# Sink attention with features on partitions: rotary parts in tiles of four heads, half of the softmax on ScalarE

## The chip, the cores and the metric

The kernel runs on the 8 cores of one Trainium2 chip. Each core takes 2 of the 16 sequences of 128 tokens with 256 features and runs all twelve sublayers of a four-layer decoder on them; nothing is exchanged between cores. The metric is the device time in microseconds of the slowest core. The engines are named as in the profile: PE is TensorE, DVE VectorE, ACT ScalarE, POOL GpSimd and SP SyncE.

## The reference

Only the seventh sublayer, sink attention, is touched. It is computed on the layer-normalised residual, for every sequence (s = 128 tokens, so the window of 128 masks nothing):

```python
H, HKV, D = (32, 8, 64);  SCALE = D ** (-0.25)
q = einsum('bqm,muh->bquh', hidden, Wq) + bq      # 32 heads of 64
k = einsum('bkm,mvh->bkvh', hidden, Wk) + bk      # 8 heads of 64
v = einsum('bkm,mvh->bkvh', hidden, Wv) + bv
# rotary on interleaved (even, odd) pairs: even*cos - odd*sin, odd*cos + even*sin
q = _interleaved_rope(q, cos, sin) * SCALE;  k = _interleaved_rope(k, cos, sin) * SCALE
k = repeat(k, 4, axis=2);  v = repeat(v, 4, axis=2)
scores = einsum('bquh,bkuh->buqk', q, k)
combined = concatenate([scores, sinks per head], axis=-1)   # one more logit per head
probs = softmax(combined);  attn = probs[..., :-1]
out = einsum('buqk,bkuh->bquh', attn, v)
return einsum('bquh,uhm->bqm', out, Wo) + bo
```

The result is added to the residual.

## The kernel before, in words

Every sublayer hands one program to each engine; the engines run them in their written order and meet only at semaphores. `sink_attention` (L2037 on) starts the third part of the program, behind a barrier of all engines; `context_attention` and the second experts follow. Its order of work is written out by hand as numbered steps, and each engine's program goes through the same steps.

**Pieces.** A core projects its tokens in twelve pieces of 512 columns, six for each of its two sequences (`KINDS`: k, v and four of q). In a piece the normalised features of one sequence are the stationary operand and 512 columns of the weights stream by (L2125), so the result has tokens on partitions. DVE adds the bias (L2247, or L2243 for v) and makes the cosine part and the two halves of the sine part (L2254, L2257, L2259); POOL adds the parts (L2102); PE transposes the four 128-column blocks (L2134) and ACT copies them out to `qT` or `kT` (L2200). One bank takes the pieces for the most part, a second one the odd pieces early on.

**Units.** There are eight units of eight heads: a sequence `i` and a pair of key heads `a`, with four query heads for each key head. `SLOT` gives the step in which a unit's scores are made; its probabilities are transposed two slots later (`LAG_T`), multiplied with v three slots later (`LAG_O`) and with the output weights four slots later (`LAG_Y`). Within one step PE goes through piece, transposes of a rotated piece, scores (L2145, 64 rows of the array per matmul, the two key heads on different rows and in different banks), transposes of probabilities (L2156), values (L2167) and output (L2177). For a unit, DVE takes the maximum of each head (L2268), the maximum with the sink (L2272), subtracts it (L2276 for the sink, L2278 for the scores, out of PSUM into `sm`), and PE may write the next scores after that (`moved`). ACT takes the exponential of all eight heads in one instruction (L2205) and of the sinks (L2204). One slot later DVE sums the heads (L2230), adds the sink (L2233) and inverts (L2236), and POOL multiplies the probabilities (L2108). ACT copies the transposed probabilities (L2193) and the attention output (L2209) out of PSUM.

**The end.** Units 0 to 3 belong to sequence 0 and units 4 to 7 to sequence 1, with one output bank `y_bank`. DVE adds sequence 0 to the residual at step `SLOT[3 + LAG_Y]`, starts its norm, and later, behind the split of the gate and four low halves of the next experts' weights (L390, which wait for ACT's four rounds L383, written after ACT's last step), adds sequence 1 (L2225). That add ends the sublayer. PE then keeps its clock with 12 idle matmuls (L192, 24 instructions). SP loads the weights of three later sublayers at the start of this one, and `round_select` makes ACT wait for one of them ahead of its first step.

Of the kernel before, what the change touches and what calls it, by code (L numbers as in the profile page):

```python
# [20 lines left out]
ALU = mybir.AluOpType  # L21
ACT = mybir.ActivationFunctionType
AX = mybir.AxisListType.X
# [2016 lines left out]
def sink_attention(core):  # L2040
# [5 lines left out]
    nc, HD = core.nc, 64  # L2046
    w = core.weights("L2a")
    proj = {n: w[n].rearrange("p (k n) -> p k n", k=KD) for n in "qkv"}
    wo = w["o"].rearrange("p (m n) -> p m n", m=16)
    KINDS = ["k", "v", "q0", "q1", "q2", "q3"]  # L2050
    NK = len(KINDS)
    NP, NU = 2 * NK, 8
    ROPES = [n for n in range(NP) if KINDS[n % NK] != "v"]
    NR = len(ROPES)
    LAG_X = 3
    SLOT = [6, 7, 9, 10, 12, 13, 14, 15, 16, 17, 18, 19]
    LAG_T, LAG_O, LAG_Y = 2, 3, 4
    STEPS = 20
    SM = 3
    block = core.sublayer()  # L2060
# [4 lines left out]
    raw, cos_part, sin_part, turned_in = (carve(2, 512) for _ in range(4))  # L2065
    qT, kT, v = carve(2, 16, P), carve(2, 4, P), carve(2, 512)
    sm, pT, oT = carve(SM, 2, 512), carve(2, 512), carve(2, 512)
    peak, sinks, sink_part, total = carve(2, 8), carve(32), carve(2, 8), carve(2, 8)
    p_bank, x_bank, s_bank, t_bank, o_bank, y_bank = (
        core.bank[0], core.bank[1], core.bank[2:4], core.bank[4:6], core.bank[6], core.bank[7])  # L2070


    piece_bank = lambda n: t_bank[1] if n % 2 == 1 and n < SLOT[LAG_T] else p_bank
# [4 lines left out]
    piece_made, piece_done, parts_done, roped = sem("piece_made"), sem("piece_done"), sem("parts_done"), sem("roped")  # L2078
    rope_turned, rope_done = sem("rope_turned"), sem("rope_done")
    scores_made, peaks, peak_done, moved = sem("scores_made"), sem("peaks"), sem("peak_done"), sem("moved")  # L2080
    exp_done, summed, total_done, total_inv, p_done = (
        sem("exp_done"), sem("summed"), sem("total_done"), sem("total_inv"), sem("p_done"))
# [12 lines left out]
    def _(pool):  # L2095
        for step in range(STEPS):
            if step in ROPES:
                r = ROPES.index(step)
                pool.wait_ge(parts_done, r + 1)
                if r >= 2:  # L2100
                    pool.wait_ge(rope_turned, r - 1)
                nc.gpsimd.tensor_tensor(turned_in[:, r % 2, :], cos_part[:, r % 2, :], sin_part[:, r % 2, :],  # L2102
                                        ALU.add).then_inc(roped, 1)
            if step in SLOT[:NU]:
                u = SLOT.index(step)
# [6 lines left out]
    def _(pe):  # L2112
        n_tensor(pe)
        pe.wait_ge(s["features_done"], B)
        pe.wait_ge(core.weights_loaded["L2a"], 16)
        for step in range(STEPS):
            if step < NP:
                n, i, kind = step, step // NK, KINDS[step % NK]
                rhs = proj["q"][:, :, 512 * int(kind[1]):512 * int(kind[1]) + 512] if kind[0] == "q" else proj[kind]
                if n >= SLOT[LAG_T]:  # L2120
                    pe.wait_ge(piece_done, n)
                elif n >= 2:
                    pe.wait_ge(piece_done, n - 1)
                for k in range(KD):
                    last = nc.tensor.matmul(piece_bank(n)[:, :], xcur[:, k, i * P:(i + 1) * P], rhs[:, k, :],  # L2125
                                            start=(k == 0), stop=(k == KD - 1))
                last.then_inc(piece_made, 1)
            if step - LAG_X in ROPES:
                r = ROPES.index(step - LAG_X)
                pe.wait_ge(roped, r + 1)  # L2130
                if r:
                    pe.wait_ge(rope_done, r)
# [3 lines left out]
                last.then_inc(rope_turned, 1)  # L2136
# [852 lines left out]
```

## Time and profile before

| | |
|---|---|
| median of 3 runs | 621.8 us (619.85 to 626.38) |
| profiled execution | 618.59 us |
| its span, slowest core (core 3) | 616.8 us; the cores have 612.5 to 616.8 us |
| mean granted clock, core 3 | 0.967 |
| busy share of the span | PE 88%, PEld 73%, DVE 64%, ACT 53%, POOL 42% |
| sink attention, core 3 | from the barrier at 418.4 us to its last add at 506.4 us |
| its weights | 6800 KB in one load, 23.4 us to landing, issued a sublayer ahead |

A row of a timeline gives the start in us from the span's start, how long the merged instructions took, engine, source line, operation, and in brackets how long the engine had been idle and what released it. The ends of matmuls are modelled and those of neighbours overlap, so the step from one group's start to the next is the better measure of what a group costs. A row of the groups gives the busy time and the mean of one instruction, then the idle time just before the group. A float32 matmul appears as two instructions.

### The profile page before, as it was taken

To read this page: it belongs to the slowest core of one execution; us is meant where nothing else is said; L and a number is where in the kernel's file an instruction comes from. 1 tells how busy PE (TensorE), PEld (TensorE's weight loads), DVE (VectorE), ACT (ScalarE), POOL (GpSimd) and SP (SyncE) were. 2 spreads that over 40 slices of the span, in tenths; PEclk is the share of its full clock that TensorE was granted. 3 is DMA by queue.
4 is the path that set the end of the run, shared out by engine and by line. 5 is a ranking of instruction groups with operands and counts; after the bars stand their busy time and mean duration, and the time that the engine had idled before them with its cause. 6 is when DMAs were issued, how large, how long until landed. Compare 5 with 4: busy or idle time off the path is not lost. (4 is left out here: it accounts for less than half of the span.)

```text
span 616.8 us, 10769 instructions; the slowest of 8 cores (612.5 to 616.8 us)
## 1 busy us (share of the span) xinstructions
PE 541.7 (88%) x3820; PEld 451.7 (73%) x3820; DVE 394.4 (64%) x1042; ACT 326.7 (53%) x727; POOL 261.2 (42%) x234
## 2 busy tenths in 40 slices
PE   3999987898799889998879998899768898999997
PEld 2999974555599779995447798785345567789997
DVE  2578756999455456676784743336998846675554
ACT  5877733997665465543346564421224442446663
POOL 2556534010458244412785844323334220135883
PEclk9999997898899999999989999899899998998999
DMA  8990008400191380005000002915000009800000
GB/s 235 330 294 3 2 1 262 166 1 2 54 314 54 105 313 2 2 1 217 24 1 2 1 1 69 340 47 209 13 0 1 1 8 327 297 1 1 2 2 18
DMA packets 4085, 57.35 MB, mean 93 GB/s; under 512 B 576, under 2 KB 832, under 8 KB 1856
## 3 DMA queue, kind: packets, MB, share of 16 engines
q1 hardware_dynamic: 4032, 56.66, 27.4%
q8 instruction: 31, 0.51, 0.3%
q14 instruction: 22, 0.18, 0.1%
HBM read 56.40 MB, written 0.26 MB: 92 GB/s over the span
## 5 line engine op out<-in xcount | busy, mean ns | idle before, releaser
L390 POOL TENSOR_TENSOR exact_parts<-arena,exact_parts 128x768 fp32r<-128x768 f32 x37 | 68.3, 1850 | 31.0 <-PE bank L1205 23.6
L383 ACT ACTIVATE exact_parts<-arena 128x768 fp32r<-128x768 f32 (+1 forms) x43 | 34.6, 825 | 28.2 <-PE bank L1205 25.8
L251 POOL TENSOR_TENSOR norm_sb<-norm_sb,half_sb 128x1 f32<-128x1 f32 x24 | 13.7, 581 | 83.7 <-DVE norm_sb L216 42.1
L192 PE MATMUL bank<-const_sb 128*128 128x128 f32 x300 | 39.3, 287 | 5.7 <-DMA const_sb<-in_const 4.1
L192 PEld LDWEIGHTS bank<-const_sb 128*128 128x128 f32 x300 | 38.0, 202 | 6.5 <-DMA const_sb<-in_const 4.1
L1170 PE MATMUL bank<-exact_parts 128*128 128x256 f32 x156 | 41.8, 289 | 0.0
L1171 PE MATMUL bank<-exact_parts 128*128 128x256 f32 x156 | 41.6, 287 | 0.0
L1271 DVE TENSOR_TENSOR exact_parts<-bank,exact_parts 128x256 fp32r<-128x256 f32 x39 | 16.5, 424 | 31.6 <-ACT exact_parts L1231 31.6
L490 PE MATMUL bank<-exact_parts 128*128 128x256 f32 x96 | 26.7, 298 | 6.2 <-ACT exact_parts L589 6.2
L1176 PE MATMUL bank<-exact_parts 128*128 128x256 f32 x156 | 32.1, 288 | 0.0
L917 ACT ACTIVATE arena<-arena 128x256 f32<-128x256 f32 x64 | 29.0, 504 | 5.3 <-DVE arena L984 5.3
L1171 PEld LDWEIGHTS bank<-exact_parts 128*128 128x128 f32 x156 | 30.6, 196 | 0.0
L1170 PEld LDWEIGHTS bank<-exact_parts 128*128 128x128 f32 x156 | 30.6, 196 | 0.0
L2108 POOL TENSOR_TENSOR arena<-arena 128x1024 f32<-128x1024 f32 x8 | 15.2, 1900 | 36.1 <-DVE arena L2236 36.1
L456 POOL TENSOR_TENSOR exact_parts<-arena,exact_parts 128x512 fp32r<-128x512 f32 x16 | 23.5, 1466 | 11.1 <-ACT exact_parts L589 11.1
L1474 POOL TENSOR_TENSOR exact_parts<-arena,exact_parts 128x768 fp32r<-128x768 f32 x8 | 16.2, 2028 | 27.9 <-ACT exact_parts L1605 27.9
L849 PE MATMUL bank<-const_sb,arena 128*128 128x128 f32 x128 | 21.2, 296 | 6.9 <-ACT arena L910 5.2
L984 DVE CUSTOM_DVE_ANT_0 arena<-arena 128x256 f32<-128x256 f32 x64 | 26.7, 454 | 0.0
L2125 PE MATMUL bank<-arena,xn_features 128*128 128x512 f32 x48 | 24.1, 640 | 2.2 <-DVE arena L2247 1.6
L491 PE MATMUL bank<-exact_parts 128*128 128x256 f32 x96 | 25.7, 288 | 0.0
L755 POOL TENSOR_TENSOR arena<-ctx_features,arena 128x256 f32<-128x256 f32 x8 | 6.0, 758 | 45.6 <-PE bank L863 44.4
L642 DVE TENSOR_TENSOR exact_parts<-arena,exact_parts 128x768 fp32r<-128x768 f32 x16 | 21.9, 1368 | 4.8 <-ACT exact_parts L589 4.8
(404 smaller groups left out, 1831.3 us busy)
## 6 DMA issues: line engine op xcount, KB each, us to landing
arena<-in_w_L0a SPq DMA_DIRECT2D x7, 1280.0 KB, 23.7
arena<-in_w_L3late SPq DMA_DIRECT2D x1, 8064.0 KB, 29.4
arena<-in_w_L2a SPq DMA_DIRECT2D x1, 6800.0 KB, 23.4
arena<-in_w_L1a SPq DMA_DIRECT2D x1, 6280.0 KB, 22.8
arena<-in_w_L1x SPq DMA_DIRECT2D x1, 6272.0 KB, 22.0
arena<-in_w_L0f SPq DMA_DIRECT2D x1, 6088.0 KB, 23.6
arena<-in_w_L1f SPq DMA_DIRECT2D x1, 3608.0 KB, 13.1
arena<-in_w_L3f SPq DMA_DIRECT2D x1, 1552.0 KB, 13.7
```

Source lines behind the costliest of these rows:

```text
L192: core.nc.tensor.matmul(bank[:, D:D + P], core.ident, core.ident, start=True, stop=True)
L383: self.nc.scalar.activation(exact(self.high[:, i % self.slots, :]), self.chunk(i), ACT.Copy).then_inc(self.high_done, 1)
L390: on.tensor_tensor(exact(self.low[:, i % self.low_slots, :]), self.chunk(i), self.high[:, i % self.slots, :], ALU.subtract).then_inc(self. ...
L456: nc.gpsimd.tensor_tensor(low(r, part), pairs[:, r, lo:hi], wh[:, r % SLOTS, lo:hi], ALU.subtract).then_inc(wl_vo_done, 1)
L490: nc.tensor.matmul(bank, wide(high(h // 2, part))[:, i, k, :], xh[:, k, :], start=(k == 0), stop=False)
L491: nc.tensor.matmul(bank, wide(high(h // 2, part))[:, i, k, :], xl[:, k, :], start=False, stop=False)
L917: last = nc.scalar.activation(probs[:, u % SM, half * D:(half + 1) * D], sm[:, u % SM, half * D:(half + 1) * D], ACT.Exp, bias=peak_neg[:, ...
L984: last = nc.vector.tensor_tensor_reduce(out=part, in0=part, in1=fill[:, half * D:(half + 1) * D], scale=1.0, scalar=3e38, op0=ALU.add, op1 ...
L1170: nc.tensor.matmul(banks[n], high[:, n * KD + k, :], xh[:, k, :], start=(k == 0), stop=False)
L1171: nc.tensor.matmul(banks[n], high[:, n * KD + k, :], xl[:, k, :], start=False, stop=False)
L1176: last = nc.tensor.matmul(banks[n], low[:, n * KD + k, :], xh[:, k, :], start=False, stop=(k == KD - 1))
L2125: last = nc.tensor.matmul(piece_bank(n)[:, :], xcur[:, k, i * P:(i + 1) * P], rhs[:, k, :], start=(k == 0), stop=(k == KD - 1))
```

## The change

The pieces are turned round. For q and k the weights are the stationary operand and the features of both sequences (256 columns) stream by, so the result has features on partitions. The columns of the weights are reordered on the host: a piece holds four heads, and it makes one 128-feature tile of their 32 even features each, and one of the odd features, in the two halves of a bank. There are eight q pieces, two k pieces and, as before, two v pieces; `PIECES` gives a new order, and two banks alternate. No rotated piece is transposed or copied by ACT. DVE makes the rotary parts with two instructions out of PSUM that add the bias as a scalar per partition and multiply with tables of cosines and sines (from the weights' load, no longer from the constants); POOL adds the two parts straight into `qT` or `kT`.

A head's 64 features now lie on 32 partitions in two tiles, so its scores are a sum of two matmuls with 32 rows each (even tile, odd tile). A unit is a sequence, four key heads and two query heads for each; four key heads lie on the four row quarters. The first two quarters are issued, then PE waits for its own `half_made`, then the other two follow into the same two banks. In the softmax the maximum with the sink and its negation are one instruction. The four heads of bank 0 go to ACT: four exponentials straight out of PSUM with bias and a sum each (`heads_done`). The four of bank 1 go as before, over DVE, ACT and a sum on DVE. The next scores wait for both banks. The exponential's table is loaded ahead of the steps by a small instruction. Units alternate between the two sequences, each of which has its own output bank, so both outputs end with the last two units; DVE adds sequence 0 in the last step. There are 19 steps where there were 20, and the weights' load is 1772 columns narrower.

```diff
-    KINDS = ["k", "v", "q0", "q1", "q2", "q3"]
-    SLOT = [6, 7, 9, 10, 12, 13, 14, 15, 16, 17, 18, 19]
+    PIECES = ["k0", "q0", "q1", "v0", "v1", "q2", "q3", "k1", "q4", "q5", "q6", "q7"]
+    SLOT = [4, 5, 8, 9, 11, 12, 13, 14, 15, 16, 17, 18]
+    unit = lambda u: (u % 2, u // 4, u // 2 % 2)
...
+    y_bank = [core.bank[7], core.bank[0]]
...
     @block.gpsimd
-                if r >= 2:
-                    pool.wait_ge(rope_turned, r - 1)
-                nc.gpsimd.tensor_tensor(turned_in[:, r % 2, :], cos_part[:, r % 2, :], sin_part[:, r % 2, :],
+                nc.gpsimd.tensor_tensor(out.rearrange("p e n -> p (e n)"), even_part[:, r % 2, :], odd_part[:, r % 2, :],
                                         ALU.add).then_inc(roped, 1)
-            if step in SLOT[:NU]:
+            if step in SLOT[1:NU + 1]:
...
     @block.tensor
+                    for e in range(2):
+                        for k in range(KD):
+                            last = nc.tensor.matmul(bank[:, e * N:(e + 1) * N], weights[:, k, e * P:(e + 1) * P], xcur[:, k, :],
+                                                    start=(k == 0), stop=(k == KD - 1))
...
-                for h in range(4):
-                    last = nc.tensor.transpose(x_bank[:, h * P:(h + 1) * P],
-                                               turned_in[:, r % 2, h * P:(h + 1) * P], core.ident)
...
                 if u:
+                    pe.wait_ge(heads_done, u)
                     pe.wait_ge(moved, u)
-                for m in range(4):
+                for pair in range(2):
+                    if pair:
+                        pe.wait_ge(half_made, u + 1)
                     for e in range(2):
-                        last = nc.tensor.matmul(s_bank[e][:, m * P:(m + 1) * P],
-                                                qT[e * HD:(e + 1) * HD, i, 4 * a + m, :],
-                                                kT[e * HD:(e + 1) * HD, i, a, :], start=True, stop=True)
+                        for m in range(2):
+                            for j in (2 * pair, 2 * pair + 1):
+                                lanes, slot = slice(QUAD * j, QUAD * (j + 1)), 2 * pair + m
+                                last = nc.tensor.matmul(s_bank[j % 2][:, slot * P:(slot + 1) * P],
+                                                        qT[lanes, 4 * g + 2 * half + m, e, i * P:(i + 1) * P],
+                                                        kT[lanes, g, e, i * P:(i + 1) * P],
+                                                        start=(pair == 0 and e == 0 and m == 0), stop=(e == 1), skip_group_check=True)
...
     @block.scalar
+        nc.scalar.activation(first_exp, w["sinks"][:, 0:8], ACT.Exp)
         expert.round_select(act)
...
-                nc.scalar.copy(out, fours(x_bank[:, :])).then_inc(rope_done, 1)
             if step in SLOT[:NU]:
+                act.wait_ge(peak_done, u + 1)
...
+                for m in range(4):
+                    last = nc.scalar.activation(sm[:, u % SM, 0, m * P:(m + 1) * P], s_bank[0][:, m * P:(m + 1) * P], ACT.Exp,
+                                                bias=peak_neg[:, u % 2, m:m + 1], scale=0.125,
+                                                accum_out=total[:, u % 2, m:m + 1])
+                last.then_inc(heads_done, 1)
                 act.wait_ge(moved, u + 1)
-                nc.scalar.activation(sm[:, u % SM, :, :], sm[:, u % SM, :, :], ACT.Exp, scale=0.125).then_inc(exp_done, 1)
+                nc.scalar.activation(sm[:, u % SM, 1, :], sm[:, u % SM, 1, :], ACT.Exp).then_inc(exp_done, 1)
...
     @block.vector
-                    nc.vector.tensor_tensor(raw[:, r % 2, :], piece_bank(n)[:, :], bias, ALU.add).then_inc(piece_done, 1)
-                    nc.vector.tensor_tensor(cos_part[:, r % 2, :].rearrange("p (a d) -> p a d", a=16), halves,
-                                            cos.to_broadcast([P, 16, 32]), ALU.mult)
...
+                    nc.vector.scalar_tensor_tensor(out=halves(even_part[:, r % 2, :]), in0=twice_bank(bank[:, 0:N]),
+                                                   scalar=w["bqk"][:, at:at + 1], in1=halves(cos_sin),
+                                                   op0=ALU.add, op1=ALU.mult)
+                    nc.vector.scalar_tensor_tensor(out=halves(odd_part[:, r % 2, :]), in0=twice_bank(bank[:, N:2 * N]),
+                                                   scalar=w["bqk"][:, at + 1:at + 2], in1=halves(sin_cos),
+                                                   op0=ALU.add, op1=ALU.mult).then_inc(parts_done, 1)
...
-                nc.vector.tensor_tensor(peak[:, u % 2, :], peak[:, u % 2, :], sink, ALU.max).then_inc(peak_done, 1)
+                nc.vector.scalar_tensor_tensor(out=peak_neg[:, u % 2, :], in0=peak[:, u % 2, :], scalar=-0.125,
+                                               in1=sinks_neg[:, eight], op0=ALU.mult, op1=ALU.min).then_inc(peak_done, 1)
...
-                for e in range(2):
-                    last = nc.vector.tensor_tensor(fours(sm[:, u % SM, e, :]), fours(s_bank[e][:, :]),
+                nc.vector.scalar_tensor_tensor(out=fours(sm[:, u % SM, 1, :]), in0=fours(s_bank[1][:, :]), scalar=0.125,
...
-            if step == SLOT[3 + LAG_Y]:
+            if step == STEPS - 1:
                 add_to_x(0)
```

## Rows read from the trace of the kernel before

**Rows 1.** Windows: stretch, length, busy PE, PEld, DVE, ACT, POOL; clock, DMA share, GB/s.

```profile
433.90:467.80 33.90, 22.66 (x127) 12.85 (x126) 31.94 (x58) 11.04 (x19) 12.41 (x9) 0.90 0.00 1
467.80:506.30 38.50, 34.01 (x215) 23.32 (x215) 26.01 (x50) 18.09 (x34) 11.25 (x7) 1.00 0.00 1
```

**Rows 2.** Timeline of PE, one steady unit: start, us, line, count.

```profile
474.04 1.16 PE L2145 MATMUL bank<-arena 64*128 64x128 f32 x16 [0.62 <-DVE arena L2278]
475.13 1.09 PE L2156 MATMUL bank<-const_sb,arena 128*128 128x128 f32 x8
476.15 1.08 PE L2167 MATMUL bank<-arena 128*64 128x512 f32 x4
477.16 1.99 PE L2177 MATMUL bank<-arena 128*128 128x256 f32 x8
479.04 0.63 PE L2134 MATMUL bank<-const_sb,arena 128*128 128x128 f32 x4
480.31 1.16 PE L2145 MATMUL bank<-arena 64*128 64x128 f32 x16 [0.64 <-DVE arena L2278]
```

**Rows 3.** Timeline of PE, first pieces and two places after waits.

```profile
420.36 7.13 PE L2125 MATMUL bank<-arena,xn_features 128*128 128x512 f32 x16 [0.59 <-ACT xn_features L294]
...
441.12 1.16 PE L2145 MATMUL bank<-arena 64*128 64x128 f32 x16 [3.72 <-DVE arena L2278]
...
442.21 3.51 PE L2125 MATMUL bank<-arena,xn_features 128*128 128x512 f32 x4
...
459.22 1.67 PE L2156 MATMUL bank<-const_sb,arena 128*128 128x128 f32 x8
```

**Rows 4.** Groups by line and form, DVE in 405 to 530 us; mean ns.

```profile
L2278 DVE TENSOR_TENSOR arena<-bank,arena 128x512 f32<-128x512 f32 x16 | 10.2, 680 | 0.0
...
L2268 DVE TENSOR_REDUCE arena<-bank 128x4 f32<-128x512 f32 x16 | 9.9, 661 | 0.0
...
L2230 DVE TENSOR_REDUCE arena<-arena 128x8 f32<-128x1024 f32 x8 | 9.7, 1216 | 4.3 <-ACT arena L2205 4.3
...
L2254 DVE TENSOR_TENSOR arena<-arena,const_sb 128x512 f32<-128x512 f32 x10 | 9.6, 956 | 0.3
...
L2247 DVE TENSOR_TENSOR arena<-bank,arena 128x512 f32<-128x512 f32 x10 | 6.8, 683 | 4.5 <-PE bank L2125 4.5
...
L2257 DVE SCALAR_TENSOR_TENSOR arena<-arena,const_sb 128x256 f32<-128x256 f32 x10 | 4.1, 414 | 0.0
```

**Rows 5.** Timelines of POOL and DVE, one probability multiply and the peak beside it.

```profile
476.85 1.90 POOL L2108 TENSOR_TENSOR arena<-arena 128x1024 f32<-128x1024 f32 x1 [4.18 <-DVE arena L2236]
...
477.96 0.81 DVE L2272 TENSOR_TENSOR arena<-arena 128x8 f32<-128x8 f32 x1
```

**Rows 6.** Groups by line and form, ACT in 405 to 530 us.

```profile
L2193 ACT COPY arena<-bank 128x512 f32<-128x512 f32 x16 | 8.6, 589 | 20.5 <-PE bank L2167 17.0 <-PE bank L2156 3.6
...
L2209 ACT COPY arena<-bank 128x512 f32<-128x512 f32 x8 | 4.6, 578 | 1.3 <-PE bank L2167 1.3
```

**Rows 7.** Timeline of ACT in the last attention, two neighbouring softmax rows.

```profile
545.45 0.48 ACT L2681 ACTIVATE arena<-bank,arena 128x256 f32<-128x256 f32 x1 [0.84 <-DVE arena L2694]
...
545.91 0.47 ACT L2681 ACTIVATE arena<-bank,arena 128x256 f32<-128x256 f32 x1
```

**Rows 8.** Timelines of PE, 32-row matmuls of channel attention, two and four.

```profile
120.64 0.39 PE L833 MATMUL bank<-exact_parts 32*128 32x256 f32 x2
...
120.64 0.50 PE L833 MATMUL bank<-exact_parts 32*128 32x256 f32 x4
```

**Rows 9.** Timelines of PE and DVE, the end of sink attention.

```profile
502.62 3.72 PE L2177 MATMUL bank<-arena 128*128 128x256 f32 x16
...
503.89 2.50 DVE L390 TENSOR_TENSOR exact_parts<-arena,exact_parts 128x512 fp32r<-128x512 f32 x4 [8.04 <-ACT exact_parts L383]
...
506.38 0.42 DVE L2225 TENSOR_TENSOR x_tokens<-bank,x_tokens 128x256 f32<-128x256 f32 x1
```

**Rows 10.** Timeline of ACT, its wait for the expert weights.

```profile
428.61 0.63 ACT L373 ACTIVATE exact_parts<-arena 128x512 fp32r<-128x512 f32 x1 [8.30 <-DMA arena<-in_w_L2f]
```

More of the change, by code:

```diff
@@ L2117, in _ @@
             if step < NP:
[L2118 to L2126, printed above, removed]
@@ L2127, in _ @@
[L2127 to L2136 removed]
+                n, kind, t = step, PIECES[step][0], int(PIECES[step][1])
@@ new lines, in _ @@
+                bank = piece_bank[n % 2]
+                if n >= 2:
+                    bank_read(n - 2)
+                if kind == "v":
+                    for k in range(KD):
+                        last = nc.tensor.matmul(bank[:, :], xcur[:, k, t * P:(t + 1) * P], wv[:, k, :],
+                                                start=(k == 0), stop=(k == KD - 1))
+                else:
+                    weights = (wq if kind == "q" else wk)[:, :, t, :]
+                    for e in range(2):
+                        for k in range(KD):
+                            last = nc.tensor.matmul(bank[:, e * N:(e + 1) * N], weights[:, k, e * P:(e + 1) * P], xcur[:, k, :],
+                                                    start=(k == 0), stop=(k == KD - 1))
@@ L2148, in _ @@
+                    if pair == 0:
+                        last.then_inc(half_made, 1)
                 last.then_inc(scores_made, 1)
@@ L2160, in _ @@
                 u = SLOT.index(step) - LAG_O
-                i, a = u // 4, u % 4
+                i, g, _ = unit(u)
                 pe.wait_ge(pT_done, u + 1)
+                pe.wait_ge(v_done, i + 1)
                 if u:
                     pe.wait_ge(oT_done, u)
-                for e in range(2):
-                    kv = 2 * a + e
-                    last = nc.tensor.matmul(o_bank[e * HD:(e + 1) * HD, :], v[:, i, kv * HD:(kv + 1) * HD],
-                                            pT[:, e, :], start=True, stop=True)
+                for j in range(4):
+                    kv, e, two = 4 * g + j, j % 2, slice(j // 2 * N, (j // 2 + 1) * N)
+                    last = nc.tensor.matmul(o_bank[e * HD:(e + 1) * HD, two], v[:, i, kv * HD:(kv + 1) * HD], pT[:, e, two],
+                                            start=True, stop=True)
                 last.then_inc(o_made, 1)
@@ L2171, in _ @@
                 u = SLOT.index(step) - LAG_Y
-                i, a = u // 4, u % 4
+                i, g, half = unit(u)
                 pe.wait_ge(oT_done, u + 1)
-                if a == 0 and i:
-                    pe.wait_ge(core.x_added, s["n"] + 1)
-                for m in range(4):
-                    last = nc.tensor.matmul(y_bank[:, 0:D], oT[:, u % 2, m * P:(m + 1) * P], wo[:, 4 * a + m, :],
-                                            start=(a == 0 and m == 0), stop=(a == 3 and m == 3))
-                if a == 3:
+                if u == 1:
+                    bank_read(NP - 2)
+                for c in range(4):
+                    last = nc.tensor.matmul(y_bank[i][:, 0:D], oT[:, u % 2, c * P:(c + 1) * P],
+                                            wo[:, 4 * (2 * g + c // 2) + 2 * half + c % 2, :],
+                                            start=(u < 2 and c == 0), stop=(u >= NU - 2 and c == 3), skip_group_check=True)
+                if u >= NU - 2:
                     last.then_inc(y_made, 1)
```

132 lines of the change are left out of this document (65 added, 67 removed).

## The prediction

> **What bounds the kernel now.** I read the timelines of PE and DVE through sink attention, then the windows, then the groups. In the first half (434 to 468 us) DVE is busy 31.9 of 33.9 us and PE only 22.7, with a mean granted clock of 0.90; in the second half PE has 34.0 of 38.5 at full clock [rows 1]. So the first half is DVE's. Its rotary work per q or k piece is the bias add, the cosine part and two sine halves, 683 + 956 + 414 + 414 ns (the second half costs what the first does), 2.47 us, ten times [rows 4]. In the second half units follow each other every 6.27 us, from one score group at 474.04 to the next at 480.31, and before each PE waits 0.6 us for DVE's L2278 [rows 2]. The loop there is scores, maxima, subtraction, next scores, with the sum and inversion of the previous unit in DVE's queue. PE's work in that period is 5.0 us (scores 1.09, transposes 1.02, values 1.01, output 1.88) and 0.5 us or so for a rotated piece [rows 2]. The end is DVE's add of sequence 1 at 506.38, behind the last output matmuls (from 502.62) and the four low halves (503.89, 2.50 us) [rows 9]. What follows waits for this add, so a gain there is passed on whole: the later loads are issued at the end of the sublayer and move with it.
>
> **The change, part by part, PE.** The ten groups of rotated transposes go. A piece of q or k keeps its array work (the sum of columns is the same) but as eight instructions of 256 columns like the output's: 1.88 us, or 1.78 as half of the doubled group of 3.72 less one tail of 0.16 [rows 2, 9]; four pieces took 7.13 us before, 1.74 each [rows 3]. I take 1.83. Values and output keep their columns: 1.01 and 1.88. Scores are the dear part. Each is two matmuls of 32 rows, so 32 instructions a unit instead of 16. On 64 rows the 16 ran as eight pairs in 1.09 us, so 0.11 a pair and about 0.2 for the start and end [rows 2]. That pairs also form on 32 rows is seen in channel attention: two matmuls in the 0.39 us of one, four in 0.50 [rows 8]. Eight more pairs give 1.98 us. The wait for `half_made` adds a full stop: last matmul's end (0.28 of pipeline), signal (0.1), restart (0.2), less the 0.11 of an unbroken step, about 0.45. No row shows PE waiting for itself; the bounds are 0 (the signal hidden) and 1.0. Scores: 2.4 us, bounds 2.0 and 3.0, and 4.1 in a rival. PE's unit is then 2.4 + 1.02 + 1.01 + 1.88 = 6.31 us.
>
> **DVE.** A piece becomes two instructions of 512 from PSUM with one tensor in SBUF; nearest is the bias add, 683 ns each, 1.36 us [rows 4], so 11 us leave the ten pieces. A scalar pointer may cost a little more; I bound a piece at 1.5. Per unit the sum falls from 1024 to 512 elements (1.22 to 0.67, the price of L2268), one of two subtractions of 0.68 goes, the maxima stay at 1.24 for the two [rows 4]. The small maximum with the sink reads two tensors in SBUF and stretches until POOL's multiply ends: 0.81 us, with POOL working from 476.85 to 478.75 and this one from 477.96 [rows 5]. The new `peak_neg` instruction is of the same kind and takes 0.2 us without POOL; with POOL I let it end when the multiply does. DVE's unit is 4.2 us at most, and it no longer bounds.
>
> **ACT.** It loses ten copies of 0.59 and gains four exponentials with a sum. The nearest rows have 256 columns from PSUM and follow each other every 0.46 us [rows 7]; copies of 512 take 0.59 [rows 6], those of 256 about 0.38, so 128 columns less save 0.1: I take 0.35 each, 1.4 for four, with 0.46 (1.84) as the upper bound. With the exponential of 512 (0.5), the sink's, 1.07 for the probabilities' copies and 0.58 for the output's [rows 6] ACT has 3.8 us a unit. The table load and `first_exp` fall in the time in which ACT waits for the expert weights until 428.61 [rows 10], ahead of the first heads; without that cover they would cost 1.3 to 1.5 us once.
>
> **POOL and SP.** Rotary adds and multiplies are as many as before. POOL's multiply (1.90 us [rows 5]) still lies a slot ahead of its transposes. SP issues the same loads; this sublayer's is 13% narrower and had landed before the barrier, worth nothing.
>
> **The sum, by walking the queues.** PE starts at 420.36 [rows 3]. Five pieces end at 429.5; scores 0 until 431.9, q2 until 433.7. Scores 1 need ACT's heads 0: 431.9 + 0.1 + 1.24 + 0.2 + 1.4 + 0.1 = 434.95, until 437.35. q3 and k1 follow; q4 needs DVE to have read q3, which it does after maxima 1 (to 441.1), so q4 ends at 443.0. Scores 2 until 445.4, transposes 0 and q5 until 448.25. Heads 2 come behind q4's rotation, the sum of unit 1 and POOL's multiply (447.45): 449.1, so scores 3 run until 451.55, transposes 1, values 0, q6 and q7 until 457.25, scores 4 until 459.65, unit steps until 463.55. From here PE has no long wait: heads 4 are done at 463.4. Scores 5, 6 and 7 start every 6.31 us, scores 7 end at 478.6. Then three times 3.91 (490.3), values 7 (491.3), output 6 (493.2), output 7 (495.1). DVE adds sequence 0 at 493.3 and starts its norm, 1.3 us; then the gate's split 0.25 and four low halves 2.50 [rows 9]; sequence 1 is added at 497.3. That add stands at 506.38 now [rows 9]: 9.1 us earlier. Before, the halves were nearly over when the last output came; now the late add of sequence 0 puts them behind it, and of the 11 us at PE's end 2 are lost there.
>
> The profiled execution took 618.6 us (span 616.8), 3.2 below the median of 621.8; so 609.5 against its own time and **612.7 us** against the median.
>
> **Rivals.**
> - **ACT and the stop hold the loop** (0.16). Heads stand behind the copies of the transposed probabilities: scores 2.4 + transposes 1.02 + copies 1.07 + heads at the upper bound 1.84 and signals make 6.6, and where the sums are not read out in the pipeline (0.40 + 0.19 each) 7.1. That is 0.3 to 0.8 a unit above PE's 6.31; over seven units 2 to 5.6 us, with scores at 3.0 another 4: gain 1 to 5 us, about 618. For: no row shows this form from PSUM. Against: rows 7.
> - **The clock falls again** (0.12). After PE had waited 3.72 us four instructions took 3.51 where steps of 0.44, as in the first pieces, and a tail make 1.9, and a transposition group 1.67 instead of 1.09 [rows 2, 3]: that is 1.2 GHz in place of 2.4 GHz. My walk has waits of 1.2 us only, so I charge nothing. If two such places stay, 2 x 2 us: 616.7. The Trainium skill's "TensorE: Matmul & The Clock Gate" (Part 1) says the throttled state is the default and activity releases it; by it also the 32-row stretches with their stops would be at risk, and the first half's 0.90 agrees that waits bring it down.
> - **Slower: the 32-row matmuls of a pair run one after the other** (0.10). Each head's second product is added to its first in the same bank, and rows 8 hold only matmuls that write once. Place: L2145's successor, on PE's path eight times. Price: 32 x 0.11 + 0.45 + 0.1 = 4.1 us, 1.7 more a unit, 13.6 in all: 4.5 slower, 626.3. It decides from 3.5 us a unit (2.4 + 9.1/8). For: twice the instructions. Against: the 64-row pairs and rows 8.
> - **Nothing gained** (0.08): several small ones together eat it, or the change only moves the wait to the tail; 621.
> - **More** (0.04): all four quarters at once. Scores at 1.3 us, then the loop of maxima and heads binds at about 4.8 to 5.2 and some 8 us more go: 604. The wait on `half_made` speaks against, since two quarters are through before the others start. The Trainium skill's "TensorEngine Tiling (Array Packing)" (Overview, Theoretical Speedup) gives up to 4x for contractions of 32 rows; the row of this case shows pairs.
>
> The forecast itself has 0.50. About 1% (6 us) is what a measurement of this kernel can tell from no change; faster means below 615.6. From the cases: forecast 0.50, more 0.04 and a little of the first rival give faster 0.55; the clock, ACT and nothing gained mostly lie within: 0.32; slower 0.13, the slower rival and what I have not seen. The range goes from 606 (scores at 2.0, 3 us, and the runs' own spread) to 622, which takes in the first four cases but the slow one.
>
> **What would show each step.** Scores: 32 instructions, next group 2.4 us after their start; above 3.5 the forecast falls. Heads: four in 1.4 to 1.9 us. DVE's busy time in the sublayer down by 20 us or more, a piece at 1.4. PE without a wait over 1.5 us, clock 1.0 throughout. Units every 6.3 us from scores 4 on. The add of sequence 1 at about 497 with the low halves just ahead of it; and everything after it as long as before. If the units come every 7 us, or if PE idles in the steady half, my bound is wrong.

## The result and the profile after

The changed kernel takes 0.9894 times what the kernel before takes, interval 0.9862 to 0.9926, from 34 and 35 runs: some 6.6 us, or 1.1%, less. This ratio is meant to leave out runs in which cores of a die ran at a lower granted clock throughout, but it seems to do so fully for the changed kernel alone, and so it may flatter the change, as the ratios further down may (by 0.003 to 0.004). The figures behind this: 14 runs of the changed kernel count, 612.3 to 617.3 us, with a mean of 614.9; divided by 0.9894 that is 621.5 us for the kernel before, whose 16 runs below 622 us have a mean of 619.5. Against those 16 the ratio is 0.9926 and the gain 4.6 us. The profiled execution took 617.3 us, 1.3 less than the one before; but there one core stands 4.5 us behind the next, and the mean of the eight spans fell from 614.5 to 609.7, by 4.8, which agrees with the smaller figure. The spans and clocks of the cores, profile of after:

```profile
core 0: 606.7 us, clock 0.977
...
core 2: 606.2 us, clock 0.980
core 3: 609.5 us, clock 0.975
core 4: 615.4 us, clock 0.966
core 5: 610.3 us, clock 0.972
core 6: 609.9 us, clock 0.969
core 7: 610.9 us, clock 0.978
```

Cores 4 to 6 have the lowest clocks. I therefore measure sink attention alone, from the start of the first projection to the start of DVE's last add, core by core. Before, that stretch is 86.0 us on three cores and 86.7 on five. After, it is 80.74 us on five cores and 83.75 on cores 4, 5 and 6; within each of these two classes it repeats to 0.05 us. The forecast was 76.9. The mean over the cores fell from 86.5 to 81.9, by 4.6. Two windows over exactly this stretch on core 3, the first of before, the second of after (stretch, length, busy PE, PEld, DVE, ACT, POOL, then clock, DMA share, GB/s):

```profile
420.36:506.38 86.02, 70.29 (x378) 42.77 (x379) 68.63 (x125) 30.81 (x56) 28.25 (x19) 0.96 0.11 40
```

```profile
419.91:500.65 80.74, 73.85 (x558) 56.82 (x559) 48.97 (x97) 33.19 (x111) 28.38 (x19) 1.00 0.11 43
```

DVE's load fell by 19.7 us, PE's rose by 3.6, and ACT's by 2.4, as its ten copies became 32 short exponentials with their sums. The timeline of PE on core 3 of after, from unit 4 to the end (start, us, line, count, idle before and who ended it):

```profile
457.40 2.39 PE L2154 MATMUL bank<-arena 32*128 32x128 f32 x32
459.72 1.09 PE L2168 MATMUL bank<-const_sb,arena 128*128 128x128 f32 x8
460.74 1.08 PE L2180 MATMUL bank<-arena 128*64 128x256 f32 x8
461.76 1.99 PE L2190 MATMUL bank<-arena 128*128 128x256 f32 x8
464.51 2.38 PE L2154 MATMUL bank<-arena 32*128 32x128 f32 x32 [0.76 <-issue]
...
467.84 1.08 PE L2180 MATMUL bank<-arena 128*64 128x256 f32 x8
...
471.61 2.38 PE L2154 MATMUL bank<-arena 32*128 32x128 f32 x32 [0.76 <-issue]
...
486.94 1.08 PE L2180 MATMUL bank<-arena 128*64 128x256 f32 x8 [1.02 <-ACT arena L2229]
...
494.70 3.72 PE L2190 MATMUL bank<-arena 128*128 128x256 f32 x16
```

L2154 are the scores: 32 instructions on 32 rows, and the transposes follow 2.32 us after their start. L2168, L2180 and L2190 are transposes, values and output; their starts are 1.02 apart, as in [rows 2]. The period is 7.10 us (464.51 to 471.61). Ahead of scores 5, 6 and 7 PE stands still for 0.76 us each time, and the row calls the releaser "issue", no engine at all. Who it is shows on ACT's timeline of core 3:

```profile
464.89 0.61 ACT L2229 COPY arena<-bank 128x512 f32<-128x512 f32 x1
469.03 1.07 ACT L2209 COPY arena<-bank 128x512 f32<-128x512 f32 x2 [3.53 <-PE bank L2180]
469.99 0.38 ACT L2219 ACTIVATE arena<-bank,arena 128x128 f32<-128x128 f32 x1
470.25 0.21 ACT L2219 ACTIVATION_READ_ACCUMULATOR arena<-bank,arena 128x1 f32 x1
470.34 0.38 ACT L2219 ACTIVATE arena<-bank,arena 128x128 f32<-128x128 f32 x1
...
471.28 0.23 ACT L2219 ACTIVATION_READ_ACCUMULATOR arena<-bank,arena 128x1 f32 x1
```

ACT idles 3.5 us, is let go by PE's values (L2180) of the same period, copies the transposed probabilities (L2209) and only then makes the four heads (L2219), the last of which ends at 471.5; the scores start at 471.61.

The time behind the sublayer changed too. From the last add to the end of the span it is 110.4 or 110.5 us on all eight cores before, and after it is 108.8 or 108.9 on six, 109.5 on core 1 and 110.2 on core 4. Some 0.2 us of that lies in the next sublayer, whose first add comes 7.99 us behind this one's last add before and 7.76 after. Most of the rest is the clock in the second experts. Two windows of core 3, before and after, 45 to 55 us behind the last add:

```profile
551.40:561.40 10.00, 9.59 (x67) 9.15 (x66) 5.70 (x25) 5.14 (x11) 4.37 (x4) 0.83 0.01 2
```

```profile
545.70:555.70 10.00, 9.59 (x77) 9.13 (x78) 6.17 (x27) 6.34 (x14) 5.62 (x4) 1.00 0.01 2
```

In this window all eight cores have a clock of 0.83 before; after, core 4 has 0.83 and the other seven have 1.00. So 1.6 of the 7.3 us by which the span of core 3 is shorter lie behind the sublayer. Whether the change causes this, no run here shows: nothing in that part of the program was changed.

### The profile page after: what moved, and what is told of

Its sections match the earlier page's. It is cut to its first block and busy times, and to the rows that moved or that the text cites. A ratio compares the mean times of both kernels' runs of the same rounds, so it can differ in the third digit from the quotient of the medians.

```text
span 615.4 us, 11114 instructions; the slowest of 8 cores (606.2 to 615.4 us)
## 1 busy us (share of the span) xinstructions
PE 546.8 (89%) x3980; PEld 467.0 (76%) x3980; DVE 374.0 (61%) x1014; ACT 329.1 (53%) x782; POOL 261.8 (43%) x234
## 5 line engine op out<-in xcount | busy, mean ns | idle before, releaser
L1171 PEld LDWEIGHTS bank<-exact_parts 128*128 128x128 f32 x156 | 30.8, 197 | 0.0
L1170 PEld LDWEIGHTS bank<-exact_parts 128*128 128x128 f32 x156 | 30.7, 197 | 0.0
L2209 ACT COPY arena<-bank 128x512 f32<-128x512 f32 x16 | 8.6, 589 | 31.0 <-PE bank L2180 25.6
L1176 PEld LDWEIGHTS bank<-exact_parts 128*128 128x128 f32 x156 | 24.8, 196 | 0.0
L490 PEld LDWEIGHTS bank<-exact_parts 128*128 128x128 f32 x96 | 19.1, 199 | 7.4 <-DVE exact_parts L274 7.4
```

What stands on the lines that cost most here:

```text
L490: nc.tensor.matmul(bank, wide(high(h // 2, part))[:, i, k, :], xh[:, k, :], start=(k == 0), stop=False)
L1170: nc.tensor.matmul(banks[n], high[:, n * KD + k, :], xh[:, k, :], start=(k == 0), stop=False)
L1171: nc.tensor.matmul(banks[n], high[:, n * KD + k, :], xl[:, k, :], start=False, stop=False)
L1176: last = nc.tensor.matmul(banks[n], low[:, n * KD + k, :], xh[:, k, :], start=False, stop=(k == KD - 1))
```

## Experiments

The steps between the starts of successive score groups carry the verdicts, so here they are for all kernels, on cores at full clock outside the sublayer. A second figure is that of the cores on which the clock fell after the wait ahead of unit 3; in the row of before it is that of the five cores whose step from unit 4 to 5 is longer. The 83.75 of after holds one more fall on each of its three cores (a step of 8.44 on core 5, one of 8.54 on core 6, 1.4 us behind scores 7 on core 4). The column 4 to 7 has the three steps up to scores 7; the stretch is that from the first projection to the last add.

| kernel | units 0-1 | 1-2 | 2-3 | 3-4 | 4 to 7 | stretch |
|---|---|---|---|---|---|---|
| before | 7.23 | 9.13 | 7.89 | 9.66 | 6.26 / 6.95, 6.27, 6.28 | 86.0 / 86.7 |
| after | 5.57 | 8.18 | 6.76 | 8.00 / 9.6 | 7.11, 7.10, 7.10 | 80.74 / 83.75 |
| heads first | 5.57 | 8.18 | 6.76 | 8.00 / 9.6 | 6.76, 6.27, 6.28 | 78.70 / 80.3 |
| two pT | 5.57 | 8.18 | 6.76 | 8.00 / 9.6 | 6.77, 6.27, 6.28 | 77.68 / 79.3 |
| softmax on DVE | 5.47 | 9.47 | 6.67 | 9.56 | 6.67, 6.27, 6.28 | 80.97 |
| two pT and tail | 5.57 | 8.18 | 6.76 | 8.00 / 9.6 | 6.77, 6.27, 6.28 | 75.50 / 77.1 |
| DVE and tail | 5.47 | 9.47 | 6.67 | 9.56 / 11.2 | 6.67, 6.27, 6.28 | 78.8 / 80.4 |
| filled wait | 5.57 | 8.18 | 6.71 | 8.01 | 6.77, 6.27, 6.28 | 75.46 |

The first four experiments ran first at a time when most cores showed a granted clock of 0.81 in the steady half (the kernel before took 643.6 us then); three of them were run again later, and the table has the later runs.

**Is it the order of ACT's queue, or its load?** The copies are put behind the heads, the exponential and the sink's.

```diff
-            if step in SLOT[LAG_T:LAG_T + NU]:
-                u = SLOT.index(step) - LAG_T
-                act.wait_ge(p_turned, u + 1)
...
             if step in SLOT[:NU]:
                 u = SLOT.index(step)
...
+            if step in SLOT[LAG_T:LAG_T + NU]:
+                u = SLOT.index(step) - LAG_T
+                act.wait_ge(p_turned, u + 1)
...
```

> ACT's order within a step is changed alone: the four head exponentials, the exponential of the other bank and the sinks' come ahead of the copies of the transposed probabilities. In the changed kernel a core without a clock drop takes 80.7 us from its first projection to its last add, and units 4 to 7 follow each other every 7.10 us, PE waiting 0.76 us before each score group. Theory: those copies stand ahead of the heads in ACT's queue and wait themselves for the previous unit's value matmuls (one buffer of transposed probabilities), so the chain is scores, transposes, values, copies, heads. Then the wait is gone here, units come every 6.3 us (PE's own work), the last copies' waits shrink, and the stretch is 78.3 us (77.8 to 79.0). Rival: the four exponentials themselves and the stop between the halves of the scores set the pace; then the period stays above 7.0 and the stretch at 80.7.

In this first run units 4 to 7 followed each other every 7.44 us at a clock of 0.81, where the changed kernel's order (in the tail experiment, which leaves the loop alone) gave 7.87. Repeated:

> ACT's order alone once more, for cores at full clock. Theory: the same as with two buffers: units 4 to 7 every 6.27 us and a stretch of 77.7 us, or 79.3 on cores with a fall of the clock. Rival: since the copies of the transposed probabilities now come after heads, exponential and sinks, the value matmuls wait for them and a part of the gain is lost: stretch 78.5 us or more.

The period is 6.27 us: the order alone takes 0.8 us a unit away, with the same instructions on ACT. The stretch, 78.70 us, is what the rival had said (78.5 or more): it shortens by only 2.04 us on cores without a fall, since the copies (L2224 in this kernel) are now late behind the exponential, and the transposes of the next unit wait until they have emptied its banks. In the tail, with no scores between, that shows; PE's timeline on core 0 of this kernel has

```profile
480.31 1.99 PE L2190 MATMUL bank<-arena 128*128 128x256 f32 x8
483.14 1.06 PE L2168 MATMUL bank<-const_sb,arena 128*128 128x128 f32 x8 [0.84 <-ACT arena L2224]
```

a new wait of the transposes of unit 6 on the copies of unit 5.

**What do the copies wait for?** There is one `pT`, so the copies of unit u wait for `o_made` of u-1, the values of the same period. With a second one they wait for their own transposes only.

```diff
-    pT = carve(2, 512)
+    pT = carve(4, 512)
...
-                if u:
-                    act.wait_ge(o_made, u)
+                if u >= 2:
+                    act.wait_ge(o_made, u - 1)
                 for e in range(2):
-                    last = nc.scalar.copy(pT[:, e, :], t_bank[e][:, :])
+                    last = nc.scalar.copy(pT[:, 2 * (u % 2) + e, :], t_bank[e][:, :])
```

> The order of the changed kernel is kept and the transposed probabilities get two buffers in turn, so that their copies wait for the value matmuls of two units back. Theory (copies held up by the values of the previous unit): copies start right after the transposes, 1.0 us earlier, heads 1.0 us earlier, PE's wait of 0.76 us before the scores is gone, period 6.3 us, stretch 78.3 us. Rival (it is the copies' own 1.07 us ahead of the heads, not their wait): a part remains, period 6.6 to 7.1, stretch 79.5 to 80.7.

In the first run it is 7.44 us on the four cores at 0.81 and 6.27 on four at full clock. Repeated:

> The kernel with two buffers of transposed probabilities once more, since on the chip of the first look most cores had a low granted clock. Theory: on cores at full clock units 4 to 7 follow each other every 6.3 us and the stretch from first projection to last add is 78.3 us, against 80.7 in the changed kernel. Rival, after the first look (a core at full clock had the period of 6.27 us and yet 80.05 us in all): what is saved in the steady units comes back in the early half or at the end, stretch 79.8 to 80.7 us.

The stretch is 77.68 us on four cores and 79.3 on the others, 3.06 less than after's where no clock falls, and within 0.8 of the 76.9 that I had forecast. ACT's timeline on core 0, then PE's:

```profile
461.69 0.37 ACT L2219 ACTIVATE arena<-bank,arena 128x128 f32<-128x128 f32 x1 [0.64 <-DVE arena L2289]
...
466.74 1.07 ACT L2209 COPY arena<-bank 128x512 f32<-128x512 f32 x2 [2.45 <-PE bank L2168]
467.70 0.38 ACT L2219 ACTIVATE arena<-bank,arena 128x128 f32<-128x128 f32 x1
```

```profile
467.65 1.99 PE L2190 MATMUL bank<-arena 128*128 128x256 f32 x8
469.57 2.39 PE L2154 MATMUL bank<-arena 32*128 32x128 f32 x32
471.89 1.09 PE L2168 MATMUL bank<-const_sb,arena 128*128 128x128 f32 x8
...
475.85 2.39 PE L2154 MATMUL bank<-arena 32*128 32x128 f32 x32
```

The copies now start at 466.74, released by the transposes (L2168, from 465.61), and the heads are done ahead of PE's need. PE has no gap between output and scores, and the period of 6.28 is PE's own work. The first step, 6.77, is longer because the heads of unit 4 wait for DVE's maximum with the sink (L2289, at 461.69), which runs beside POOL's multiply as in [rows 5]. Of the 3.06 us, 2.0 are in the steps of the table and 1.07 behind scores 7: the wait of 1.02 us at 486.94 in after is gone too, because the copy of the outputs (L2229) stood in the same queue behind the same late copies. The profiled execution took 612.8 us.

**What did the move to ACT bring?** All heads go back to DVE: no heads and no `heads_done`, two subtractions, one exponential of 1024 and a sum of 1024.

```diff
-                for m in range(4):
-                    last = nc.scalar.activation(sm[:, u % SM, 0, m * P:(m + 1) * P], s_bank[0][:, m * P:(m + 1) * P], ACT.Exp,
...
-                nc.scalar.activation(sm[:, u % SM, 1, :], sm[:, u % SM, 1, :], ACT.Exp).then_inc(exp_done, 1)
+                nc.scalar.activation(sm[:, u % SM, :, :], sm[:, u % SM, :, :], ACT.Exp).then_inc(exp_done, 1)
```

> One part of the change undone: all eight heads of a unit go the old way (DVE scales and shifts both banks, ACT takes one exponential of 1024 columns, DVE sums 1024), the features stay on partitions. Theory: DVE has 5.2 us a unit and PE 6.3, so DVE does not bind once the rotary work is halved, and no head has to wait behind the copies: period 6.3 us, stretch 78 to 79.5 us, shorter than the 80.7 of the changed kernel; the gain of the change comes from the rotary part alone. Rival: DVE's relief by ACT carries part of the gain; then this is slower than the changed kernel, 83 to 86 us, with PE waiting for DVE's second subtraction.

In that run two cores at full clock showed 6.27 in the steady half. Repeated:

> The kernel with all eight heads of a unit on DVE once more, for cores at full clock. Theory: stretch 78 to 79.5 us, shorter than the changed kernel's 80.7: the move of four heads to ACT gave nothing and put ACT's queue on the path. Rival: 80.7 or more, as DVE's extra 1.2 us a unit delays the early units.

Four cores at full clock give 80.97, above the 78 to 79.5 that I had expected: as shipped, the move to ACT is worth nothing on a core whose clock holds (80.74) and loses 2.8 us on one where it falls. It gains 1.29 us between units 1 and 2 and, where its own clock holds, 1.56 between 3 and 4; it gives back 0.44, 0.83 and 0.82 in the three steps from unit 4, 0.19 in two early ones, and 0.4 behind scores 7. What I had missed is on PE's timeline of core 1:

```profile
438.66 1.99 PE L2137 MATMUL bank<-xn_features,arena 128*128 128x256 f32 x8 [1.52 <-DVE arena L2264]
...
447.25 2.77 PE L2153 MATMUL bank<-arena 32*128 32x128 f32 x32 [1.53 <-DVE arena L2284]
449.96 1.97 PE L2167 MATMUL bank<-const_sb,arena 128*128 128x128 f32 x8
```

and in a window of the same core:

```profile
430.00:440.00 10.00, 7.31 (x54) 6.14 (x55) 9.78 (x17) 2.31 (x4) 4.44 (x4) 1.00 0.00 1
```

DVE is busy 9.8 of 10 us there, so the bank of q4 comes free late; and after the second wait the transposes take 1.97 us for 1.09: here the clock fell on all four cores.

**The tail.** ACT's four expert rounds, the split of the gate and DVE's four low halves move from the end of the sublayer into the two slots after the last unit, ahead of the add of sequence 0. ACT's part of the edit; DVE's is alike, with `expert.rest`:

```diff
-        for i in range(AHEAD):
-            expert.round(act, i)
+            if step in SLOT[NU:NU + 2]:
+                for i in (0, 1):
+                    expert.round(act, 2 * SLOT.index(step) - 2 * NU + i)
```

> The changed kernel with ACT's four rounds, the gate's split and DVE's four low halves moved from the end of the sublayer into the steps of the ninth and tenth slot. Theory: at the end the low halves (2.5 us) stand between the add of sequence 0 and that of sequence 1, whose output has been ready for 2.2 us; with them gone the last add comes when the last output group ends: stretch 80.7 - 2.2 = 78.5 us. Rival: the moved work delays the copies and inversions of the last units by as much as it saves (5 us of ACT and DVE work in a chain that has 0.8 us to spare): 80 to 82 us.

DVE's timeline on core 7 of this kernel, a core at full clock through these microseconds, against core 3 of after:

```profile
513.88 1.29 DVE L390 TENSOR_TENSOR exact_parts<-arena,exact_parts 128x512 fp32r<-128x512 f32 x2 [2.52 <-ACT exact_parts L383]
516.55 0.42 DVE L2248 TENSOR_TENSOR x_tokens<-bank,x_tokens 128x256 f32<-128x256 f32 x1 [1.38 <-PE bank L2190]
...
518.28 0.42 DVE L2248 TENSOR_TENSOR x_tokens<-bank,x_tokens 128x256 f32<-128x256 f32 x1 [0.43 <-PE bank L2190]
```

```profile
496.74 0.42 DVE L2247 TENSOR_TENSOR x_tokens<-bank,x_tokens 128x256 f32<-128x256 f32 x1 [9.36 <-PE bank L2190]
...
498.24 2.48 DVE L390 TENSOR_TENSOR exact_parts<-arena,exact_parts 128x512 fp32r<-128x512 f32 x4
500.65 0.41 DVE L2247 TENSOR_TENSOR x_tokens<-bank,x_tokens 128x256 f32<-128x256 f32 x1
```

In after DVE sits idle for 9.4 us, adds sequence 0, and then makes four low halves until 500.7, though the last output group (from 494.70, 3.72 us) is over at 498.4. From the start of the last output group to the last add it is 500.65 - 494.70 = 5.95 us in after and 518.28 - 514.52 = 3.76 here (its last group starts at 514.52): 2.19 us, as my "2 us are lost there" had it. For the whole time this run gives no ratio.

**Both, and the DVE kernel with the tail.**

> Two buffers of transposed probabilities and the low halves moved ahead of the end, together. Theory: both gains add: the end gives 2.2 us, as seen with the low halves alone, the buffers 0.7 to 2.4: stretch 76.1 to 77.9 us on a core at full clock; device time 9 to 11 us below the kernel before, ratio about 0.984. Rival: the low halves hit the chain that the buffers freed, and only one of the two gains is left: 78.5 us.

> Two buffers and the low halves moved ahead once more, for a ratio beside the filled kernel on the same chip. Theory: ratio to the kernel before 0.980 to 0.986 and 1 to 2 us more than the filled kernel on the slowest core; stretches 75.5 and 77.1 us as before. Rival: no difference that can be measured between the two, if the slowest core is set by the time before this sublayer.

> All eight heads on DVE and the low halves moved ahead of the end. Theory: as good as the kernel with two buffers, or better by up to 0.5 us, since with either the steady units are PE's (6.27 us each) and only the early waits differ: stretch 76 to 77.5 us, ratio to the kernel before about 0.984. Rival: DVE, with 5.2 us a unit, its rotary work and now 2.5 us of low halves in its late steps, delays the last units: stretch over 78 us.

With both edits the stretch is 75.50 us (77.68 - 2.19 = 75.49) on four cores and 77.1 on four; the gains add. The ratio to before is 0.9794 [0.9737, 0.9852]; the earlier run of this kernel gave the same stretches. The DVE kernel with the tail has 78.8 and 80.4, and 0.9839 [0.9728, 0.9951]: so with the copies out of the way the move to ACT is worth 3.3 us of the stretch, which the whole times, whose intervals overlap, can't separate. My expectation for it, 76 to 77.5 us, failed. The rival's figure, over 78, came, but not by its cause: 80.97 - 78.8 is 2.2 us, as much as the tail gives elsewhere, so the low halves delay nothing, and what is slow are the early steps of 9.47 and 9.56. In the second class of cores of the DVE kernel the fourth step takes 11.2 us.

**Is it the wait ahead of unit 3 that lets the clock fall?** PE waits there for the heads. Six idle matmuls, each of two instructions, are put in that wait, into the bank of the output that is not yet in use.

```diff
+                if u == 3:
+                    keep_clock(core, y_bank[0], 6)
                 if u:
                     pe.wait_ge(heads_done, u)
                     pe.wait_ge(moved, u)
```

> Two buffers, low halves moved ahead, and six idle matmuls (twelve instructions, 1.4 us, whose result is never read) on PE in its wait of 1.62 us before the scores of unit 3. So far half of the cores show the step from unit 3 to unit 4 as 9.6 us and a granted clock of 0.58 behind that wait, the others 8.0 us. Theory: the wait is what lets the clock fall; filled, all cores at full clock have 8.0 us there and a stretch of 75.5 us, where without it half of them have 77.1. Rival: the fall comes from something else (the 32-row scores, the other cores of the die) and half of the cores still have 9.6; or the idle matmuls delay the scores and add up to 0.3 us to all.

First what happens without them, PE on core 3 and then on core 4 of after:

```profile
449.40 2.38 PE L2154 MATMUL bank<-arena 32*128 32x128 f32 x32 [1.62 <-ACT arena L2219]
451.71 1.09 PE L2168 MATMUL bank<-const_sb,arena 128*128 128x128 f32 x8
452.74 1.08 PE L2180 MATMUL bank<-arena 128*64 128x256 f32 x8
```

```profile
450.90 2.38 PE L2154 MATMUL bank<-arena 32*128 32x128 f32 x32 [1.62 <-ACT arena L2219]
453.21 1.50 PE L2168 MATMUL bank<-const_sb,arena 128*128 128x128 f32 x8
454.64 1.98 PE L2180 MATMUL bank<-arena 128*64 128x256 f32 x8
```

The two cores did the same and waited the same 1.62 us, and yet the values take 1.08 us on one and 1.98 on the other. Two windows of core 4 of after:

```profile
453.20:456.50 3.30, 3.30 (x18) 1.87 (x16) 2.99 (x6) 0.00 (x0) 1.76 (x1) 0.58 0.00 0
482.00:486.00 4.00, 3.94 (x42) 3.26 (x42) 2.78 (x8) 0.77 (x3) 1.90 (x1) 0.81 0.02 4
```

The granted clock is 0.58 in the first, near the lower of the two levels, 1.2 GHz; core 3 has 1.00 in that window. The second is another fall, after a wait of 0.76 us; cores 5 and 6 have one too, in the steps of 8.44 and 8.54 us. Together they are the 3.0 us between 80.74 and 83.75. PE on core 1 with the wait filled:

```profile
448.39 1.50 PE L192 MATMUL bank<-const_sb 128*128 128x128 f32 x12
450.12 2.39 PE L2156 MATMUL bank<-arena 32*128 32x128 f32 x32 [0.24 <-ACT arena L2221]
452.44 1.09 PE L2170 MATMUL bank<-const_sb,arena 128*128 128x128 f32 x8
```

The stretch is 75.45 to 75.49 us on all eight cores, the step after unit 3 is 8.00 or 8.01 everywhere, and the granted clock over the sublayer is 1.00 on each. The kernel before took 620.3 us on this chip (median of 11 runs); this one has 607.9 (of 6), ratio 0.9763 [0.9703, 0.9823]: faster than both kernels of the case. The filling takes nothing off a core whose clock held (75.46 against 75.50); within this sublayer it brings the slower half to the faster one. The whole time doesn't show it: the ratio's interval overlaps that of the same kernel without the filling (0.9794), and the mean of the eight spans is 603.3 against 603.7 us. Behind the last add five cores of the filled kernel need 108.1 us, and three need 110.4 to 111.0, with a clock of 0.83 in the window 45 to 55 us behind it; without the filling (the repeated run) it is four cores with 0.83 there, and 109.4 to 110.1 us. The Trainium skill's "TensorE: Matmul & The Clock Gate" (Part 1) says that the throttled state is the default and that activity releases it. In this sublayer the traces agree: 77.1 and 75.50 without the filling, one value of 75.46 with it.

## Why the prediction was right, and where not

The direction came out. That the kernel is faster by over 1% the measurement leaves open (0.7 to 1.4%). The time by the ratio, 0.9894 x 621.8 = 615.2 us, is inside the range, 2.5 above 612.7: of 9.1 us forecast 6.6 came, or 4.6 by the more even comparison (617.2 us). Point by point, on core 3:

- **Scores.** 2.32 us forecast as 2.4. Pairs form on 32 rows when one product is added to another too. The rival of serial matmuls (4.1 us) is excluded. The stop for `half_made` is dear but no dearer than 0.36: sixteen pairs of 0.11 and 0.2 are 1.96. In the groups of weight loads on core 3 of after it is the 2.0 us of idle time, 0.25 for each of eight units, that PE itself ended:

```profile
L2154 PEld LDWEIGHTS bank<-arena 32*128 32x128 f32 x256 | 15.7, 186 | 10.4 <-issue 7.7 <-PE bank L2154 2.0 <-POOL arena L2102 0.8
```

- **DVE.** Right in the main: its busy time fell by 19.7 us where I had said 20 or more, and it no longer bounds. The groups by line and form, core 3 of after, give 747 and 741 ns for the two parts of a piece, 60 over [rows 4]'s 683, so I was nearer with my upper bound of 1.5 than with 1.36. The small maximum takes 0.81 us at 461.71, beside POOL's multiply from 460.61, and 0.17 elsewhere, as in [rows 5].

```profile
L2273 DVE SCALAR_TENSOR_TENSOR arena<-bank,arena 128x512 f32<-128x512 f32 x10 | 7.5, 747 | 5.8 <-PE bank L2137 5.8
L2276 DVE SCALAR_TENSOR_TENSOR arena<-bank,arena 128x512 f32<-128x512 f32 x10 | 7.4, 741 | 0.0
```

- **Heads on ACT.** 0.35 us from one to the next (469.99, 470.34), forecast 0.35. The table load, 1.28 us, lies in ACT's wait for the expert weights, as said.
- **The first half.** Counted from the first projection, scores 1, 2 and 4 start at 14.56, 22.74 and 37.49 us; my walk had 14.59, 22.64 and 36.9. The 0.6 at unit 4 comes of the wait of 1.62 us ahead of unit 3, which my walk had at 0.85 (448.25 to 449.1).
- **"From here PE has no long wait ... Scores 5, 6 and 7 start every 6.31 us."** This step failed, and by the sign that I had named (units every 7 us, PE idle in the steady half). They came every 7.10, 2.4 us more in three units. PE's own sum was right (6.28 without the wait, in the kernel with two `pT`). What I left out is an order and a buffer: L2209 stands ahead of the heads in ACT's queue and waits for the values of the same period. By the starts shown above the loop is scores and transposes 3.33 (464.51 to 467.84, the values' start), values and signal 1.19 (to 469.03), copies 0.96, heads and signal 1.62 (469.99 to 471.61): 7.10. The "ACT and the stop" rival named the copies and even the length, but priced it without the values, by heads that would be dear; I gave it 0.16, and called it improbable by [rows 7], which only speak for a head's price. It is this mechanism that held, with cheap heads.
- **The tail.** The 2 us lost to the low halves are shown (2.19). A wait of 1.02 us for ACT's copy of the outputs (L2229, at 486.94) I didn't have; it comes of the same order and is the last 0.8 of the 3.8 us by which 80.74 exceeds 76.9.
- **The clock.** "My walk has waits of 1.2 us only, so I charge nothing": its longest wait was short by 0.4, and three of eight cores lost 3.0 us. The rival "the clock falls again" had two places and 4 us, so it came on some cores with three quarters of its size.
- **"Everything after it as long as before."** This failed too, and in my favour: 110.4 us before and 108.9 after from the last add on core 3, most of it the clock in the second experts (0.83 before, 1.00 after), which stood in no sum of mine.

So on core 3 the sublayer gave 5.3 of the 9.1 us. The missing 3.8 are ACT's queue (2.4 us in the loop, 0.8 in the tail) and 0.6 up to unit 4; on three cores the clock took 3.0 more. That the whole time came within 2.5 us of the forecast is in part luck: 1.6 us came from behind the sublayer, and the ratio may flatter by 2 us. The rival "more" (all four quarters at once) wasn't tried.

## What to carry to other kernels

When work moves to another engine, walk that engine's queue in the order of the program, and for each instruction ahead of the new one write down what it waits for, buffers that come free among it: the price of the new instruction says little if it stands behind a copy with one buffer. A releaser of "issue" on the starving engine stood here for a wait that its row did not name; the idle time of the engine that it waited for named it. Where PE waits amid dense work (1.62 us here), compare all cores: the slowest sets the time. Idle matmuls in that wait cost nothing here, but look at the later sublayers as well before calling it a gain. And when a change is to leave the rest of the program alone, measure the rest too: 1.6 us of this one's gain lay there.

## What the runs showed of the hardware

I had expected a fall of the clock only after waits of the length of 3.7 us in [rows 3]. It came after 1.62 us, on three or four of eight cores that ran the same program with the same waits; on the three of the changed kernel it came once more, behind one of the repeated waits of 0.76 us. In the DVE kernel it came behind waits of 1.52 and 1.53 us, on all four cores that stood at full clock elsewhere. It cost 1.3 to 1.6 us each time, so the stretches fall into classes and not into a spread. The later fall, 45 to 55 us behind the last add, is of the same kind: a clock of 0.83 or of 1.00 in that window, on eight cores against none before, one against seven after and three against five in the filled kernel, and on core 4 of after, the only one with 0.83, the time from the second add of the next sublayer to the end is 101.3 us where core 3 has 99.9. Why one core's clock falls and its neighbour's holds is open.
